# Non-local attention with fp32 scores on 32-row tiles of TensorE, in place of a bf16 split

### What is the reference?

```python
x (8, 56, 56, 64) float32                      # one image on each core
xf = x.reshape(b, n, c)                         # n = 3136 tokens, c = 64
theta, phi, g = xf @ w_theta + b_theta, xf @ w_phi + b_phi, xf @ w_g + b_g   # 32 channels each
f = softmax(einsum('bnd,bmd->bnm', theta, phi), axis=-1)
out = einsum('bnm,bmd->bnd', f, g) @ w_out + b_out
x = x + out                                     # the non-local layer, float32
... three more layers follow: triangle attention, a graph layer, a Fourier layer
```

### What does the change do?

Theta and phi stay fp32, four copies of the 32 channels on 128 partitions. A score is one fp32 matmul on 32 partitions: the two key tiles of a unit use row groups 0 and 1, the maxima jobs beside them groups 2 and 3 (all four in `early`). The maximum is subtracted by a small bf16 matmul of three rows into the same bank. Score tiles rotate through three single banks, each with its own exponential, side jobs through three others. The tokens are loaded in two pieces on semaphores of their own, the identity on ScalarE's queue; ten matmuls on zeros run at the start; the function table that has both Exp and Ln is loaded once at the start. The splitting on VectorE, ScalarE and GpSimd is gone.

```diff
         engine.wait_ge(signal, value)
-X_PARTS = 4
-def load_rows(queue, dst, x, signal):
+X_FIRST = 8
+X_PARTS = (2, 4)
+def load_rows(queue, dst, x, first, rest):
     ROW, NT = 64, H // 2
     pixel = lambda u, t, rows, tiles: bass.AP(x.tensor, x.offset + (2 * t + u) * W * C, [[C, rows], [2 * W * C, tiles], [1, C]])
-    queue.dma_start(dst[0:ROW, :, :], pixel(0, 0, ROW, NT)).then_inc(signal, 16)
-    queue.dma_start(dst[ROW:2 * ROW, 0:NT - 1, :], pixel(1, 0, ROW, NT - 1)).then_inc(signal, 16)
-    queue.dma_start(dst[ROW:ROW + W, NT - 1:NT, :], pixel(1, NT - 1, W, 1)).then_inc(signal, 16)
-    queue.dma_start(dst[ROW + W:2 * ROW, NT - 1:NT, :], pixel(0, 0, ROW - W, 1)).then_inc(signal, 16)
+    for u in range(2):
+        queue.dma_start(dst[ROW * u:ROW * u + ROW, 0:X_FIRST, :], pixel(u, 0, ROW, X_FIRST)).then_inc(first, 16)
+    queue.dma_start(dst[0:ROW, X_FIRST:NT, :], pixel(0, X_FIRST, ROW, NT - X_FIRST)).then_inc(rest, 16)
+    queue.dma_start(dst[ROW:2 * ROW, X_FIRST:NT - 1, :], pixel(1, X_FIRST, ROW, NT - 1 - X_FIRST)).then_inc(rest, 16)
+    queue.dma_start(dst[ROW:ROW + W, NT - 1:NT, :], pixel(1, NT - 1, W, 1)).then_inc(rest, 16)
+    queue.dma_start(dst[ROW + W:2 * ROW, NT - 1:NT, :], pixel(0, 0, ROW - W, 1)).then_inc(rest, 16)
 def nonlocal_stage(nc, signals, x, w_theta, b_theta, w_phi, b_phi, w_g, b_g, w_out, b_out, identity, ident, tokens, later):
     PER = NQ // TT
...
-    LOW = 2 * D + 3
     PAIRS = (NK + 1) // 2
     UNITS = QC * PAIRS
     G = 15
+    PIECES = 3
+    LESS = D + PIECES
     pair = lambda u: range(2 * u, min(2 * u + 2, NK))
...
-    early += [("P", (THETA, 1)), ("G", 0)] + [("A", (0, QC - 1, t)) for t in range(PER)] + [("G", 1), ("R", 0)]
+    early += [("A", (0, QC - 1, t)) for t in range(PER)] + [("P", (THETA, 1)), ("G", 0), ("G", 1), ("R", 0)]
...
-    ahead, PER_CHUNK = [("A", (c, kc, t)) for c in range(1, QC) for kc in range(QC) for t in range(PER)], QC * PER
+    ahead, PAIRS_AHEAD = [("A", (c, kc, t)) for c in range(1, QC) for kc in range(QC) for t in range(PER)], QC * PER // 2
     given = 0
     for n in range(UNITS):
-        upto = min(-(-PER_CHUNK * (n + 5) // PAIRS), given + 3, len(ahead))
-        beside[n] = beside[n] + ahead[given:upto]
+        upto = min(2 * (-(-PAIRS_AHEAD * (n + 4) // PAIRS)), given + 4, len(ahead))
+        beside[n] = ahead[given:upto] + beside[n]
         given = max(given, upto)
     JOBS = early + [job for jobs in beside for job in jobs]
     AT = {job: n for n, job in enumerate(JOBS)}
...
-    BANK = [(4, 5, 0, 1, 2, 3)[n % 6] if n < len(early) else 4 + (n - len(early)) % 2 for n in range(len(JOBS))]
-    PROJECTED = [m for what, m in JOBS if what == "P"]
-    EARLY_P = sum(what == "P" for what, _ in early)
...
+    S_BANKS, SIDE_BANKS = (0, 1, 2), (3, 4, 5)
+    BANK = [n % 8 if n < len(early) else SIDE_BANKS[(n - len(early)) % 3] for n in range(len(JOBS))]
+    GROUP = [m[2] % 4 if n < len(early) else 2 + m[2] % 2 if what == "A" else None for n, (what, m) in enumerate(JOBS) for m in [m if what == "A" else (0, 0, 0)]]
+    tile_of = lambda c, m: c * NK + m
+    unit_of = lambda i: i // NK * PAIRS + i % NK // 2
...
-        less_high = [sb("theta_less_high", [P, 1]), sb("phi_less_high", [P, 1])]
         x_in = sb("x_in", [P, NT, C])
...
+        projected = [sb("theta", [P, N]), sb("phi", [P, N])]
...
-        probs = sb("probs", [P, 2, 2, NQ])
+        nmax_cols = sb("nmax_cols", [TT, PER, 2, D], BF16)
+        probs = sb("probs", [P, 4, NQ])
+        warm = sb("warm", [P, 512], BF16)
...
         block = ctx.enter_context(nc.Block())
-        CONSTS = 16 * 7
-        MADE = 5
...
+        WARMING = 10
         @block.sync
         def _(sp):
-            load_rows(sp, x_in, x, x_ready)
-            sp.dma_start(ident[:, :], identity).then_inc(const_in, 16)
+            load_rows(sp, x_in, x, x_first, x_rest)
             load_later(sp)
         @block.tensor
                 bank = ps[:, BANK[n], :]
                 free(BANK[n])
                 on_bank[BANK[n]] = n
+                if what == "T" and m == 0:
+                    pe.wait_ge(ident_in, 16)
+                    pe.wait_ge(x_first, 16 * X_PARTS[0])
+                if what == "T" and m == X_FIRST // PER:
+                    pe.wait_ge(x_rest, 16 * X_PARTS[1])
                 if what == "T":
                     for k in range(PER):
                         mm = pe.transpose(bank[0:C, k * P:(k + 1) * P], x_in[:, m * PER + k, :], ident[:, :])
                 if what == "P":
                     which, c = m
+                    if m == (THETA, 0):
+                        pe.wait_ge(w_in, 16 * 4)
+                        pe.wait_ge(ones_made, 1)
                     pe.wait_ge(act_out, emptied(AT["T", c])[1])
                     mm = pe.matmul(bank[:, 0:NQ], w4[which][:, :, :].rearrange("p i d -> p (i d)"), xT[:, c * NQ:(c + 1) * NQ], start=True, stop=True)
...
                 if what == "A":
                     c, kc, t = m
-                    pe.wait_ge(high_ready, max(PROJECTED.index((THETA, c)), PROJECTED.index((PHI, kc))) + 1)
-                    q = c * NQ + t * TT
-                    mm = pe.matmul(bank[0:TT, 0:NQ], high[THETA][:, q:q + TT], high[PHI][:, kc * NQ:(kc + 1) * NQ], start=True, stop=True)
+                    pe.wait_ge(act_out, max(emptied(AT["P", (THETA, c)])[1], emptied(AT["P", (PHI, kc)])[1]))
+                    r, q = D * GROUP[n], c * NQ + t * TT
+                    mm = pe.matmul(bank[0:TT, 0:NQ], projected[THETA][r:r + D, q:q + TT], projected[PHI][r:r + D, kc * NQ:(kc + 1) * NQ], start=True, stop=True)
...
+            def at_of(c, m):
+                return ps[0:KT[m], S_BANKS[tile_of(c, m) % 3], 0:NQ]
             def scores(n):
                 c, u = n // PAIRS, n % PAIRS
                 cols = slice(c * NQ, (c + 1) * NQ)
-                if n >= 2:
-                    pe.wait_ge(probs_ready, n - 1)
                 if u == 0:
-                    split = PROJECTED.index((THETA, c)) + 1 if c >= 2 else EARLY_P
-                    pe.wait_ge(lowest_ready, split)
-                    pe.wait_ge(low_h_ready, split)
+                    pe.wait_ge(act_out, emptied(AT["P", (THETA, c)])[1])
+                if n == 0:
+                    pe.wait_ge(act_out, emptied(AT["P", (PHI, QC - 1)])[1])
+                for m in pair(u):
+                    i = tile_of(c, m)
+                    if i < 3:
+                        free(S_BANKS[i])
+                    else:
+                        pe.wait_ge(probs_ready, i - 2)
+                    r = D * (m % 2)
+                    pe.matmul(at_of(c, m), projected[PHI][r:r + D, m * P:m * P + KT[m]], projected[THETA][r:r + D, cols], start=True, stop=False)
+            def less_maxima(n):
+                c, u = n // PAIRS, n % PAIRS
+                if u == 0:
                     pe.wait_ge(act_out, emptied(AT["R", c])[1])
                 for m in pair(u):
-                    if n < 2:
-                        free(2 * (n % 2) + m % 2)
-                    at, keys = ps[0:KT[m], 2 * (n % 2) + m % 2, 0:NQ], slice(m * P, m * P + KT[m])
-                    pe.matmul(at, high[PHI][:, keys], high[THETA][:, cols], start=True, stop=False)
-                    mm = pe.matmul(at, low[PHI][:, keys], low[THETA][:, cols], start=False, stop=True)
-                mm.then_inc(score_mm, 1)
+                    r = D * (m % 2)
+                    pe.matmul(at_of(c, m), ones_b[r:r + PIECES, 0:KT[m]], less[r:r + PIECES, c * NQ:(c + 1) * NQ], start=False, stop=True).then_inc(score_mm, 1)
             def values(n):
                 c, u = n // PAIRS, n % PAIRS
-                pe.wait_ge(probs_ready, n + 1)
+                pe.wait_ge(probs_ready, tile_of(c, pair(u)[-1]) + 1)
                 if n == 0:
                     pe.wait_ge(act_out, emptied(AT["G", 1])[1])
+                if u == 0 and c < 2:
+                    free(6 + c)
                 if u == 0 and c >= 2:
                     pe.wait_ge(y_ready, c - 1)
                 for m in pair(u):
                     r = 64 * (m % 2)
-                    mm = pe.matmul(ps[r:r + A, 6 + c % 2, 0:NQ], g[0:KT[m], m, :], probs[0:KT[m], n % 2, m % 2, :], start=(m < 2), stop=(m >= NK - 2))
+                    mm = pe.matmul(ps[r:r + A, 6 + c % 2, 0:NQ], g[0:KT[m], m, :], probs[0:KT[m], tile_of(c, m) % 4, :], start=(m < 2), stop=(m >= NK - 2))
                 mm.then_inc(pv_done, 1)
-            pe.wait_ge(const_in, CONSTS)
-            pe.wait_ge(cleared, 4)
-            pe.wait_ge(ones_made, 1)
-            pe.wait_ge(made, MADE)
-            pe.wait_ge(x_ready, 16 * X_PARTS)
+            pe.wait_ge(warm_ready, 1)
+            for n in range(WARMING):
+                pe.matmul(ps[:, 7, :], warm[:, 0:P], warm[:, :], start=True, stop=True)
             for n in range(len(early)):
                 side_job(n)
             pe.wait_ge(wo_in, 64)
             scores(0)
+            less_maxima(0)
             at = len(early)
```

(129 more changed lines are left out.)

5 lines of the change are left out of this document (3 added, 2 removed).

### What did one profiled run look like?

One profiled execution on the slowest core, in us unless ns is written; L12 is line 12 of the kernel. 1 busy time (PEld: TensorE's weight loads), 2 busy tenths in 40 slices (PEclk: granted clock), 3 DMA queues, 4 the chain that ended last, 5 costly groups with the idle time before them and its releaser, 6 DMA issues. The chain is left out here.

```text
span 938.1 us, 18260 instructions; the slowest of 8 cores (933.3 to 938.1 us)
## 1 busy us (share of the span) xinstructions
PE 722.4 (77%) x7906; PEld 398.3 (42%) x7906; DVE 618.9 (66%) x893; ACT 346.9 (37%) x648; POOL 87.7 (9%) x67
## 2 busy tenths in 40 slices
PE   4899999999988987756685573787885777885277
PEld 2443333333335975545564242433333423333256
DVE  4946666666436466999989457487567387567624
ACT  2233333343436366434230353515622315621112
POOL 5200000000010100000010000004004014002200
PEclk9769999999989999878787776999999799997559
DMA  2200000000000000000000000000000000000001
GB/s 62 67 0 1 1 1 1 1 1 1 1 0 1 1 2 3 3 4 2 4 4 3 1 0 1 1 0 1 1 1 0 1 1 0 1 1 0 1 2 37
DMA packets 14690, 4.99 MB, mean 5 GB/s; under 512 B 13011, under 2 KB 14611, under 8 KB 14611
## 3 DMA queue, kind: packets, MB, share of 16 engines
q1 hardware_dynamic: 13869, 3.73, 1.7%
q10 hardware_dynamic: 742, 0.09, 0.1%
HBM read 3.02 MB, written 0.80 MB: 4 GB/s over the span
## 5 line engine op out<-in xcount | busy, mean ns | idle before, releaser
L339 DVE TENSOR_REDUCE nl_part<-nl_banks 112x1 f32<-112x448 f32 x196 | 116.4, 620 | 57.6 <-PE nl_banks L185 56.1
L294 ACT ACTIVATE nl_probs<-nl_banks 128x896 f32<-128x896 f32 (+1 forms) x91 | 80.8, 888 | 131.8 <-PE nl_banks L212 131.8
L606 PE MATMUL tri_banks<-tri_area,tri_values 128*16 128x56 f32 (+1 forms) x3584 | 67.1, 239 | 52.4 <-DVE tri_area L780 51.8
L780 DVE TENSOR_TENSOR tri_area<-tri_area,tri_v2s 128x1792 f32<-128x1792 f32 x42 | 82.2, 2020 | 17.9 <-ACT tri_area L721 17.9
L225 PE MATMUL nl_banks<-nl_probs,nl_g 128*33 128x448 f32 (+1 forms) x350 | 87.6, 561 | 0.0
L606 PEld LDWEIGHTS tri_banks<-tri_area,tri_values 128*16 128x16 f32 (+1 forms) x3584 | 56.9, 107 | 63.9 <-DVE tri_area L780 46.3
L185 PE MATMUL nl_banks<-nl_phi_high,nl_theta_high 128*112 128x448 bf16 x196 | 72.9, 398 | 12.4 <-DVE nl_part L339 10.2
L1110 PE MATMUL gat_banks<-gat_gather,nodes 128*64 128x98 f32 (+1 forms) x448 | 46.2, 358 | 29.6 <-PEq L440 15.4
L211 PE MATMUL nl_banks<-nl_theta_high,nl_phi_high 128*128 128x448 bf16 (+1 forms) x175 | 63.1, 361 | 1.0 <-ACT nl_theta_low L277 0.9
L185 PEld LDWEIGHTS nl_banks<-nl_phi_high,nl_theta_high 128*112 128x112 bf16 x196 | 24.6, 134 | 91.2 <-DVE nl_part L339 65.0
L212 PE MATMUL nl_banks<-nl_theta_low,nl_phi_low 67*128 67x448 bf16 (+1 forms) x175 | 63.0, 360 | 0.0
(11 more groups left out here) (233 smaller groups left out, 1230.8 us busy)
## 6 DMA issues: line engine op xcount, KB each, us to landing
out_dram<-fft_Y SPq DMA_DIRECT2D x8, 98.0 KB
nl_x_in<-in_x_dram SPq DMA_DIRECT2D x1, 448.0 KB
nl_x_in<-in_x_dram SPq DMA_DIRECT2D x1, 432.0 KB
gat_wvp<-in_graph_wvp_dram SPq DMA_DIRECT2D x2, 192.0 KB
gat_wqk<-in_graph_wqk_dram SPq DMA_DIRECT2D x1, 256.0 KB
fft_tab<-in_dft_dram SPq DMA_DIRECT2D x1, 146.0 KB, 3.5
tri_wo<-in_L_conv_Wo_dram SPq DMA_DIRECT2D x8, 8.0 KB
gat_rows<-in_L_conv_g_dram SPq DMA_DIRECT2D x4, 32.0 KB
```

The lines of the kernel that those rows point to most:

```text
L294: act.activation(probs[0:rows, n % 2, 0:m, :], ps[0:rows, at_:at_ + m, 0:NQ], ACT.Exp).then_inc(probs_ready, 1)
L339: dve.tensor_reduce(part[:, t, kc:kc + 1], bank[0:TT, 0:NQ], AX.X, ALU.max).then_inc(dve_out, 1)
L606: mm = pe.matmul(ps[32 * g:32 * g + m, 2 + 2 * (p % 2) + ii // 7, (ii % 7) * W:(ii % 7 + 1) * W], v1s[s][:, GR * ii + g, q, :], wv_[:, buf ...
L780: return engine.tensor_tensor(wv_[:, buf, :, :, :], e, v, ALU.mult)
```

### How fast was the old version?

| | |
|---|---|
| time, median of 3 | 939.37 us (938.84 to 941.86) |
| the profiled execution: its own time | 940.0 us |
| its span on the slowest core | 938.1 us |
| mean granted TensorE clock, die 0 and die 1 | 0.892 and 0.885 |
| busy share of the span: TensorE | 77% |
| VectorE | 66% |
| ScalarE | 37% |
| GpSimd | 9% |

### What did the forecast say?

TensorE was taken to bound the non-local stage, the first 278 us. Gains of 14 (units), 5 (start), 7 (splitting), 3 (clock) and 6 (table) sum to 35 us, giving 904 us, range 880 to 930 in 8 cases of 10.

### Faster or slower?

Run time went down by 1.6%.

| | before | after |
|---|---|---|
| time, median | 939.11 us (4 runs) | 925.11 us (921.65 to 926.47, 4 runs) |
| ratio to before | | 0.9843, 95% interval 0.9809 to 0.9878 |
| the profiled execution: its own time | 940.0 us | 926.47 us |
| its span on the slowest core | 938.1 us | 924.6 us |
| mean of the eight cores' spans | 934.9 us | 917.6 us |

The account below looks back on a forecast made before the run.

Parts of the forecast that it names:

- the worth of the units: Non-local stage: a unit of two key tiles takes about 2.0 us instead of 2.16, 14 us gained over 91 units.
- The price of the steady unit: Non-local stage: scores and two maxima about 0.8 us, subtraction 0.2, values 0.88, waits 0.1; about 2.0 us a unit.
- The rival: Non-local units: row tiles overlap only two at a time, 68 us more in all, 972 us; slower given 0.07.
- The multiplication by 91: Non-local stage: the steady unit's gain, about 2.0 us against 2.16, applied to all 91 units, 14 us.
- 5 us from the start: Ahead of the units: first transpose, which waited until 11.2 us for the identity, starts earlier with tokens in two pieces.
- 7 from the splitting on VectorE: First maxima, ahead of the units: VectorE's splitting disappears from chunks of 3.91 us; six chunks gain 7 us.
- 3 from the clock: First maxima, ahead of the units: the granted clock of 0.77 may rise, 3 us gained.
- TensorE take over as the bound of the first maxima: Ahead of the units: with VectorE's splitting gone, TensorE becomes the bound; six chunks gain 7 us.
- The table: Triangle stage's normalisation: eight Ln and Exp table loads of 1.28 us fall away, part behind other waits; 6 us gained.

### Why was the prediction wrong?

Forecast were 904 us, in a range of 880 to 930, and a gain of 35 us; measured were 925.11 us, a gain of 14. The direction was right, and more than half of the forecast gain did not come; that the time lies in the range is owed to the width of the range. The step that failed is the worth of the units, the pairs of key tiles, 13 for each of the seven chunks of queries: "a unit takes about 2.0 us, where it took 2.16: over 91 units 14 us". They gained nothing; in the mean of the cores they take 218.5 us, where they took 217.0. There are two causes: at the same clock the 91 units gain only about 2 us, and they now spend 14.1 us at half clock where they spent 5.4, which takes away 3 us more.

**The price of the steady unit was right.** Scores on two row groups and maxima on the other two run side by side in 0.86 us (0.8 was forecast), the unit takes 2.02 us, and a full chunk of 13 units 30.4 us where it took 32.5. The rival, tiles that overlap only two at a time at 0.75 us more a unit, did not occur. The Trainium skill, in "TensorEngine Tiling (Array Packing)", Key Properties, says that tiles of one tiling mode work independently and that a change of the mode drains the engine. The trace agrees with the first, by those 0.86 us; no run here measures the drain by itself.

**The multiplication by 91 was wrong.** The gain of 0.14 us holds only for a unit with two maxima beside its scores. The last maxima are computed four units before the end of the sixth chunk (at 221.1 us of 229.1 on core 0). A unit without maxima took 1.75 us before, since each maxima matmul had cost its own 0.19 us; after, it still takes 2.02, since the fp32 pair lasts as long with two row groups idle. So on core 0 the four middle chunks gain 8.5 us together, the sixth nothing, and the seventh loses 4.1 (26.2 against 22.1 us). The first chunk loses too: each of its first four units has four maxima, and such a unit takes 3.52 us at the full clock, where one with three took 2.35. With dense matmuls ahead of the units to bring the clock back, this chunk takes 37.3 us from its first score matmul to the copy of its sums; before, it took 37.1 with 4.5 us of that at half clock, so about 34.9 at the full clock (an estimate: half of the 4.5 taken off). That is 2.4 us lost, and 2 us gained over all seven chunks.

The sum of the 91 units says the same. At the full clock throughout they take 212.5 us, measured on the one core that had it with the dense matmuls ahead. For the kernel before the estimate is 214.3 us, the 217.0 less half of the 5.4 us at half clock. The term of 14 us thus measures about 2 us at the same clock.

**The clock took that and more.** The units now begin at half clock and stay there long: 14.1 us in the mean of the cores and 26.5 on core 5, the slowest. Against the 212.5 us at the full clock that is a loss of 6.0 us in the mean (218.5) and 10.9 on core 5 (223.4); the kernel before lost about 2.7 (half of its 5.4). Both kernels enter their units at half clock; the full clock came back 4 to 6 us into the units before, and after, 6 to 26 us into them. Two runs tie this to the new units and their begin at half clock. With twelve dense bf16 matmuls just ahead of the first unit, the units begin at the full clock, keep it (3.0 us at half in the mean), take 214.0 us and leave the cores within 5.4 us of each other; the time is 924.5 us, no other than without them, since they put the begin of the units back by 5.3 us. And with the maxima beside the units left out the clock never comes back while they run: 371.6 us of units at half clock, TensorE busy throughout, 1079.9 us in all. The metric is the slowest core: the mean span fell by 17.3 us (934.9 to 917.6), the slowest by 13.5 (938.1 to 924.6).

**Ahead of the units the sum was right, one of its reasons was not.** Forecast were 5 us from the start, 7 from the splitting on VectorE and 3 from the clock, 15 together; the units begin 15.7 us earlier. With the new start and the table alone, the scores left in bf16, they begin 5.4 us earlier, so the splitting and the clock are the other 10.3; no run separates these two. The prediction had TensorE take over as the bound of the first maxima. At the full clock it does not: the maxima over one chunk of 448 keys take 2.26 us, and VectorE's reductions fill 2.20 of these. At half clock TensorE is the bound, and they take 4.27 us, longer than the 3.91 before. That the splitting and the clock came out at the forecast 10 us is in part luck. The ten dummy matmuls at the start have no part that the time shows: without them the kernel took 923.1 us, since TensorE waits for the projection weights until 10 us in either case.

**The table was over-rated.** Forecast were 6 us of the eight loads' 10.3; the kernel before with the table alone took 936.5 us, 3.4 us less by the ratio (0.9964, interval 0.9951 to 0.9977). Part of the loads had lain behind ScalarE's waits for VectorE, and 1.6 us are lost again between the two normalisations of the triangle stage.

Summed over the terms, in the mean of the cores: 15.7 ahead of the units, less 1.5 in the units, 3.3 behind the stage, 17.3 or so in all; less some 4 us by which the slowest core fell behind the mean further than before, that is 13.5 in the profiled executions and 14 in the medians. The forecast had no term for that spread of the cores.

What is not settled: why the half-clock stretch went on for 6 us of the units on one core and for 26 on another; which part of the new units (the fp32 scores on 32 rows or the subtraction on three rows) keeps the clock down; and what made it fall at 30 to 37 us. That is about when the small value projections begin (29 to 34 us), but nine dense matmuls spread among these did not change it, and in the kernel before the clock fell at 28 to 41 us, on three cores 13 us ahead of them.

### What carries over to other kernels?

Work that is put beside other work on free row groups is free only where there is such work: price the form in every stretch, also where the neighbour is missing or where there is more than fits beside it, before multiplying a steady unit's gain by the number of units. A busy TensorE is not a TensorE at full clock: after a change to small row tiles, look at the granted clock of the stretch on every core, and where a stretch begins at half clock, find out what it costs on the slowest core, not on the mean. Compare two kernels' stretches at the same clock before crediting a difference to the instructions. Dummy matmuls are worth their place only if nothing makes the engine wait between them and the work that they are for, and if they bring back more than they take: the twelve ahead of the units put them back by 5.3 us and brought back 4.5.

### What did the runs show of the hardware?

Four fp32 matmuls of 448 columns on 32-row tiles ran side by side in 0.86 us, counted from their start to that of the next matmul, and two alone took 0.85.

TensorE's clock stayed at half for 371.6 us on all eight cores while the engine was busy without a break, with score pairs on two row groups, short subtractions on three rows and value pairs of 33 columns each; in the last chunk of the kernel after, which does the same work but enters it at the full clock, the granted clock was 1.00 for the 26 us. The row of that chunk on core 0:

```profile
229.10:255.30 26.20, 26.12 (x127) 7.41 (x127) 8.85 (x40) 11.39 (x24) 0.00 (x0) 1.00 0.00 1
```

The Trainium skill, in "TensorE: Matmul & The Clock Gate", What's actually happening, says that a monitor sets the clock by how busy the engine has been of late and that activity lifts the throttle. By the profile's busy time alone this case does not agree: 371.66 us busy of 371.70 went with a granted clock of 0.50. The measurement decides: time busy does not by itself set the clock here.
